# Attention with a maximum: router steps in other slots, and normalised rows formed on DVE in the causal stage

## The diff under test

In the causal stage `a1`, DVE forms `r` (at h = 13) and POOL only adds the output bias to X (h = 14); `rstd` moves from h = 11 to 10. The router's root steps on POOL move from h = 1, 5, 9 to 4, 8, 12 in `a1` and to 3, 6, 7 in `a2`, and stand at the end of their slot. ACT's two pairs of scaled rows move from h = 11, 13 to 13, 14 in `a1` and to 9, 11 in `a2`. The aggregation of the router's statistics on DVE moves from h = 15 of the step before to h = 1. (In `a0`, the attention without a maximum, nothing moves.)

```diff
-                  "rstd": 11, "r": 12, "newton": 0, "unit": 1, "wn": 2, "hi": 3, "lo": 3, "sq": 7,
-                  "ss": 9, "affine": 10, "root": 13}
+                  "rstd": 10, "r": 13, "xb": 14, "newton": 0, "unit": 1, "wn": 2, "hi": 3, "lo": 3,
+                  "sq": 7, "ss": 9, "affine": 10, "root": 13}
...
+    DVE_ROWS = causal or not keep_max
+    ROOT_AT = (4, 8, 12) if causal else (3, 6, 7)
+    SCALED_AT = (13, 14) if causal else (9, 11)
...
@@ pool, prepare_r
                 last.then_inc(s["r"], 1)
+
+            def prepare_xb(b):
                 if bias:
                     pool.wait_ge(s["r"], b + 1)
...
@@ pool, step
-                    if route and b in UNIT_AT and h in (1, 5, 9):
-                        route.root(pool, UNIT_AT[b], (h - 1) // 4)
...
-                        if h == AT["r"] and keep_max:
+                        if h == AT["r"] and not DVE_ROWS:
                             prepare_r(b + AHEAD0)
+                        if h == AT.get("xb", AT["r"]) and keep_max:
+                            prepare_xb(b + AHEAD0)
+                    if route and b in UNIT_AT and h in ROOT_AT:
+                        route.root(pool, UNIT_AT[b], ROOT_AT.index(h))
...
@@ vector, step
-                        if h == AT["r"] and not keep_max:
+                        if h == AT["r"] and DVE_ROWS:
                             prepare_r(b + AHEAD0)
...
@@ vector, route_step
-                    if h == 15:
-                        route.aggr(v, UNIT_AT[b + 1])
+                if b in UNIT_AT and h == 1:
+                    route.aggr(v, UNIT_AT[b])
...
@@ scalar, step
-                        if h in (11, 13):
-                            route.scaled(act, UNIT_AT[b], (h - 11) // 2)
+                        if h in SCALED_AT:
+                            route.scaled(act, UNIT_AT[b], SCALED_AT.index(h))
```

More of the change, by code:

```diff
@@ L1481, in step, with prepare_rows @@
                             complete_yd(b - 1)
-            prepare_rstd(0)
-            if keep_max:
-                prepare_r(0)
+            def prepare_rows(b):
+                prepare_rstd(b)
+                if not DVE_ROWS:
+                    prepare_r(b)
+                if keep_max:
+                    prepare_xb(b)
+            prepare_rows(0)
             for b in range(AHEAD1):
                 if b + 1 < AHEAD0:
-                    prepare_rstd(b + 1)
-                    if keep_max:
-                        prepare_r(b + 1)
+                    prepare_rows(b + 1)
                 if normed:
@@ L1713, in _ @@
                 prepare_aggr(b)
-                if not keep_max:
+                if DVE_ROWS:
                     prepare_r(b)
@@ L1726, in _ @@
                     prepare_aggr(b + 2)
+                    if DVE_ROWS and keep_max:
+                        prepare_r(b + 2)
                 if b == 1 and not keep_max:
```

## What the kernel has to compute

```python
# a1: scores masked by tril; a2: q, k RMS-normalised, no mask
x = x + attention(layernorm(x))
# after each of them:
z = layernorm(x)
xn = (z - mean(z)) * rsqrt(var(z) + 1e-5) * gamma + beta
probs = softmax(xn @ Wr + br); scores, idx = top_k(probs, 2)
x = x + z + sum(scores * (experts(xn)[idx] - c_sel + c_total))
```

## Baseline

| what | value |
|---|---|
| time, median of 3 runs | 2306.4 us (2303.09 to 2309.99) |
| the profiled execution's own time / its span | 2297.06 us / 2295.3 us |
| stretch 1060 to 1360 us (most of `a1`), busy: PE, DVE, ACT, POOL; granted clock | 264.55, 213.97, 173.55, 198.80 us; 0.87 |
| stretch 1660 to 1960 us (most of `a2`), the same | 238.11, 222.81, 174.09, 174.97 us; 0.81 |
| `a1`: POOL `r`, two instructions, and adding the output bias to X | 1.58 us and 0.74 us |
| `a1`: root step 2 in all, from its pow to its last product (1124.63 to 1126.41) | 1.78 us |
| `a1`: ACT, two scaled rows; copy of the turned maxima (`take_minus`); exponentials of one head | 0.87; 0.60; 0.48 us |
| `a1`: ACT ends the second pair of scaled rows of step 3 at | 1129.37 us |
| `a1`: POOL starts the select of heads 10 and 11 of step 3 at, and takes | 1126.48 us, 0.77 us |
| DVE: router's statistics of four tiles, and their aggregation | 0.86 us and 0.38 us |
| `a1` step lengths between the copies `yT` at 1125.64, 1142.96, 1160.91, 1178.23, 1197.45, 1214.72, 1232.67 | 17.32, 17.95, 17.32, 19.22, 17.27, 17.95 us |
| `a2` step lengths between `yT` at 1733.71, 1753.40, 1771.55, 1791.23, 1809.38, 1828.94, 1847.09 | 19.69, 18.15, 19.68, 18.15, 19.56, 18.15 us |

### Its profile

One profiled execution on the slowest core, in us unless ns is written; L12 is line 12 of the kernel. 1 busy time (PEld: TensorE's weight loads), 2 busy tenths in 40 slices (PEclk: granted clock), 3 DMA queues, 4 the chain that ended last, 5 costly groups with the idle time before them and its releaser, 6 DMA issues. The chain is left out here.

```text
span 2295.3 us, 42576 instructions
## 1 busy us (share of the span) xinstructions
PE 1825.9 (80%) x14694; PEld 1248.6 (54%) x14694; DVE 1318.1 (57%) x3850; ACT 1145.5 (50%) x2665; POOL 1095.0 (48%) x1925
## 2 busy tenths in 40 slices
PE   4989999786858876978998879888488886688890
PEld 3678888673423433434555548777244443377780
DVE  2489999556735553656878734222587885343232
ACT  2356666544537676543665544333166754443340
POOL 3145555433545554364676771332766546125225
PEclk9999999997969898986999879999579976789995
DMA  6570000000000000000000025565000000055562
GB/s 142 83 232 1 1 1 2 1 1 1 1 1 1 2 2 1 1 1 1 2 2 2 19 67 164 164 183 153 16 20 4 2 1 27 11 158 171 167 207 80
DMA packets 101031, 120.17 MB, mean 52 GB/s; under 512 B 13794, under 2 KB 81875, under 8 KB 100692
## 3 DMA queue, kind: packets, MB, share of 16 engines
q1 hardware_dynamic: 92628, 100.68, 15.9%
q0 software_dynamic: 8192, 16.79, 2.5%
HBM read 86.72 MB, written 30.70 MB: 51 GB/s over the span
## 5 line engine op out<-in xcount | busy, mean ns | idle before, releaser
L2051 ACT ACTIVATE a2prob<-PS 128x512 f32<-128x512 f32 x256 | 144.2, 600 | 112.1 <-PE PS L1820 88.6
L1588 DVE TENSOR_REDUCE a2mx<-PS 128x4 f32<-128x1024 f32 x128 | 155.9, 1218 | 55.5 <-PE PS L1796 43.6
L2502 POOL DMA_INDIRECT gy<-rows_out,pos x96 | 90.7, 945 | 164.9 <-DMA rows_out<-m1byo 61.4
L2051 ACT ACTIVATE a1prob<-PS 128x384 f32<-128x384 f32 x256 | 116.4, 490 | 78.4 <-PE PS L1820 77.0
L1588 DVE TENSOR_REDUCE a1mx<-PS 128x6 f32<-128x768 f32 x128 | 122.0, 953 | 58.2 <-PE PS L1803 57.5
L2054 ACT ACTIVATE a0prob<-PS 128x1024 f32<-128x1024 f32 x128 | 127.4, 1028 | 51.2 <-PE PS L1820 50.5
L1413 POOL TENSOR_SCALAR_AFFINE_SELECT a1prob<-a1prob 128x256 f32<-128x256 f32 x256 | 97.8, 411 | 89.9 <-ACT a1prob L2051 89.1
L2533 DVE TENSOR_SCALAR m1bhid<-PS,m1bwr 128x256 f32<-128x256 f32 x92 | 40.3, 479 | 146.2 <-PE PS L2630 83.1
L2533 DVE TENSOR_SCALAR m1ahid<-PS,m1awr 128x256 f32<-128x256 f32 x92 | 40.3, 479 | 143.0 <-PE PS L2630 82.1
L81 PE MATMUL PS<-identb,parts 128*128 128x128 bf16 x1024 | 86.7, 238 | 27.3 <-DVE parts L1603 12.0
L2630 PE MATMUL PS<-m1axT,m1awr 128*128 128x256 f32 x368 | 92.0, 395 | 15.8 <-issue 13.1
(11 more groups left out here) (531 smaller groups left out, 5195.6 us busy)
## 6 DMA issues: line engine op xcount, KB each, us to landing
m1awr<-in_wtab SPq DMA_DIRECT2D x46, 514.0 KB
m1bwr<-in_wtab SPq DMA_DIRECT2D x46, 514.0 KB
cv_im<-turned SPq DMA_DIRECT2D x48, 129.0 KB, 4.5
rows_in<-la_blank SPq DMA_DIRECT2D x46, 128.0 KB, 2.2
m1axin<-rows_in SPq DMA_DIRECT2D x46, 128.0 KB
rows_out<-m1ayo SPq DMA_DIRECT2D x46, 128.0 KB
m1bxin<-rows_in SPq DMA_DIRECT2D x46, 128.0 KB
rows_out<-m1byo SPq DMA_DIRECT2D x46, 128.0 KB
```

Source lines behind the costliest of these rows:

```text
L1588: v.tensor_reduce(mx[:, 2 * j:2 * j + 2, :], MB[:, :, 0:SEG * seg_len].rearrange("p h (s n) -> p h s n", n=seg_len), AX.X, ALU.max).then_i ...
L2051: act.activation(prob[:, h % RING, 0:n_prob], SB[(b * NH + h) % NSB][:, 0:n_prob], ACT.Exp, scale=scale).then_inc(s["exp"], 1)
L2502: pool.indirect_dma_start(gy[:, (u * HALF + t) % GY, k, :], None, ys[u], bass.IndirectOffsetOnAxis(ap=pos[:, u, k, t:t + 1], axis=0))\
```

## On the chip

Change in run time: +0.67%.

The changed kernel takes 2320.34 us (median of 10 runs, 2315.49 to 2327.28), the kernel before 2304.43 us (10 runs, 2298.52 to 2310.54): ratio 1.0067, 95% interval 1.0052 to 1.0081, 15.9 us slower by the medians. The profiled execution took 2320.65 us, its span is 2318.9 us.

The account below looks back on a forecast made before the run. PE was taken to set the causal stage's pace, losing time to a lowered clock. Entries -6, late rows +9, clock +4 and second attention -5 gave +2 us, rounded to +1: 2307 us, range 2294 to 2318.

Parts of the forecast that it names:

- The wait itself: End of the causal router steps: PE starts turning the rows 2.3 us later, 4 x 2.3 = 9 us lost.
- The clock behind the wait: Causal router steps: a half-speed stretch may follow each PE stall, about 1 us each, 4 us lost.
- the sum: Whole kernel: -6 + 9 + 4 - 5 = +2 us, rounded down to +1 as PE catches up a little.
- The gain at the entries: Causal entries to steps 3, 5, 7 and 9: less DVE and POOL work takes back 6 of about 9 us.
- The second attention: Roots and scaled rows move earlier, PE's 0.74 us wait goes; 1.25 us in each of four router steps, 5 us gained.
- My step from "a wait goes" to "the lowered clock behind it goes": Second attention's router steps, 19.7 against 18.15 us: without PE's 0.74 us wait they gain 1.25 us each.

## Looking back

### Why the prediction was wrong

I forecast 2307 us, within 2294 to 2318, with no change as the likeliest; it took 2320.34 us, slower by 0.67%. The sum was 6 us gained at the entries, 9 us lost by a longer wait of PE, 4 us lost by the clock behind it, 5 us gained in the second attention. An entry is the interval between two copies `yT` in which DVE takes the router's statistics; the next interval, in which PE turns the scaled rows, is called the router step. There are four of each.

- **The main cause of the measured outcome is the late end of the router's steps in the causal attention.** Root step 2 at h = 12 and the scaled rows at h = 13 and 14 make PE wait about 2.8 us instead of 0.64 us before it turns them, and then work about 10 us at or near half the clock. The four router steps grew from 17.3, 17.3, 17.3 and 18.2 us to 23.3, 23.3, 24.5 and 23.8 us. With this end alone set early again, everything else of the change in place, the kernel took 2295.13 us, ratio to the kernel before 0.9924 instead of 1.0067; with it alone put into the kernel before, 2344.03 us, ratio 1.0168.
- **The wait itself: right.** I placed it by order on POOL and ACT: 2.3 us more in each of four steps, 9 us. It was 2.2 us more, 8.7 us.
- **The clock behind the wait: the step that failed.** I priced the half-speed stretch behind each stall at "about 1 us each, 4 us", with no row behind that figure. It was 24.8 - 8.7 = 16 us: 3.8, 3.8, 5.1 and 3.4 us. The price stands apart from the wait in the run with both pairs of scaled rows in slot 13 and root step 2 still at h = 12 (2308.82 us, ratio 1.0018). Its waits were all 1.95 to 1.99 us, 1.3 us above those of the early end. One of its router steps was 1.3 us longer, with the clock at 1.00; two were 5.1 us longer, with the clock down to a mean of 0.77; the fourth lay between, 3.6 us longer at 0.84. The rows of before could have told me. An entry whose clock fell took 19.26 us where a step without it took 16.4 us, a price of about 3 us after waits of only 0.78 and 0.53 us; I had these 9 us in the sum as a gain, and then took a third of that price for stalls of 3 us.
- **The gain at the entries: right in kind, under-sized.** I took back 6 of 9 us; the four entries gave the whole 9.0 us, though one of them still had a lowered clock (mean 0.90, 17.21 us). Most is owed to the aggregation and the first root steps out of the entry: with the rows back on POOL and the early end, three of four entries took 16.4 us, where they took 17.95, 19.22 and 17.95 us before. The rows on DVE gave 0.35 us more at each of these, and at the first one, where the clock fell without them, 2.8 us.
- **The second attention: the forecast gain of 5 us did not show.** The wait of 0.74 us for the scaled rows went, as forecast. But its steps 4 to 9 took 119.0 us in the mean of four executions with the changed code and 113.3 us in three with the code of before, with the lower clock more often. With only the first root step and the aggregation put back there, they took 112.96 us in the one execution traced. With that attention wholly as before, the kernel took 2318.80 us, ratio 1.0055 with an interval that overlaps that of the changed kernel, so by time it is not settled. My step from "a wait goes" to "the lowered clock behind it goes" was not borne out, and the cause of the longer steps stays open.

Term by term against the forecast: the clock +12 us, the second attention +10.7 us in the traces, the entries -3 us, other steps of the causal attention -3.7 us. They sum to 16 us. By time the change came out 13.9 us above the sum, 15.9 against 2 us; the second attention's term, a mean over single traces, is the least certain of the four.

### What to carry to other kernels

In these traces PE's granted clock often fell behind a wait, and stayed low while PE was busy again. So price a new stall of PE as the wait plus the stretch of lower clock behind it, and take that price from a stretch of the same trace in which the clock fell: here 3.4 to 5.1 us for waits of 2.8 us, and 0 to 3.8 us for waits of 2 us. A lowered clock need not cost its full length: where PE would wait later in the step anyway, the wait gets shorter instead (a step of the second attention took 18.15 us at a mean clock of 1.00 and of 0.91 alike). Read a move to later slots by the consumer that takes instructions in order: work that feeds PE must be ready before PE comes to it, and what stands between two parts on ACT (here an exponential and a copy) counts in full. Parts of one change may differ in sign; this one gains 0.8% once the late end is taken out.

### What the runs showed of the hardware

- Equal waits, unequal clocks: with both pairs of scaled rows in slot 13, four waits of PE of 1.95 to 1.99 us in one execution were followed by mean clocks of 0.77, 0.77, 0.84 and 1.00 over their steps. One step of a trace can't tell whether a wait of that size is harmless.
- More waiting need not cost more clock: with the late end put into the kernel before, waits were 6.32 to 6.36 us, and two router steps had a mean clock of 0.86 and took 24.9 and 24.6 us, hardly more than with 2.8 us of wait; the other two had 0.69 and 0.70 and took 27.9 and 28.5 us.
- A DVE instruction on 128 x 16 elements (the second part of the negated maxima) took 1.06 us instead of 0.23 us while POOL multiplied 128 x 512 elements beside it for 1.07 us. Timeline of the changed kernel:

```profile
1777.36 1.07 POOL L1398 TENSOR_TENSOR a2qk<-a2qk,a2rn 128x512 f32<-128x512 f32 x1
...
1777.46 1.06 DVE L1613 SCALAR_TENSOR_TENSOR parts<-a2mx,parts 128x16 bf16<-128x16 f32 x1
```

  The Trainium skill (GPSIMD Engine Reference, Specifications) says that GpSimd shares its SBUF interfaces with VectorE and that DVE instructions with two SBUF inputs contend for them; this one has two, and the trace agrees. It did not set the length of the step: in the run with the causal attention's rows on POOL and the early end it took the same 1.06 us, and the step took 18.21 us at clock 1.00, where 18.15 us stood before the change.
